# Butterfly products of the feed-forward weights on GpSimd inside the first cross-attention, biases as a last weight row, an earlier copy in the rotary attention, and a fourth lane in the second cross-attention

### Which function is being tuned?

```python
x = x + attn0(ln(x))                    # 16 heads of 8, causal, hidden 512, gelu, @ Wf + bf
x = x + xattn0(ln(x), ctx_1024, mask)   # 16 heads of 8, mask per query and key
x = x + ffn0(ln(x))                     # the butterflies, below
x = x + attn1(ln(x))                    # 16 heads of 64, rotary, causal, biases bq bk bv bo
x = x + xattn1(ln(x), ctx_1024, mask)   # 16 heads of 8, mask per key
x = x + ffn1(ln(x))                     # shared expert and 8 routed experts

# ffn0
h = jnp.einsum('bsd,dh->bsh', x, W_exp) + b_exp
h = butterfly(h, up_weights, D_HIDDEN)
h = jax.nn.gelu(h + up_bias, approximate=False)
h = butterfly(h, down_weights, D_HIDDEN)
y = jnp.einsum('bsh,hd->bsd', h, W_con) + b_con
return y + down_bias

# butterfly: 9 stages over 512 features
s = 2 ** stage
nb = dim // (2 * s)
yr = y.reshape(*lead, nb, 2, s)
a = yr[..., 0, :]
b = yr[..., 1, :]
w = weights[stage].reshape(nb, s, 2, 2)
na = w[..., 0, 0] * a + w[..., 0, 1] * b
nb2 = w[..., 1, 0] * a + w[..., 1, 1] * b
y = jnp.stack([na, nb2], axis=-2).reshape(*lead, dim)
```

### Which lines change?

The 54 butterfly operations of both sides (nine stages, two products and a sum for each side) leave the weights phase and VectorE, and become operations of GpSimd inside `cross0`, four in each step, with their stage weights loaded on SyncE's queue. The up side works on `W_exp` in place. The last normalised feature is now set to 1.0 in the feed-forward and in the rotary attention: a layer-normed row sums to zero, so the other 127 features carry it once the last weight row is subtracted from the others (`less_last`), and the bias takes the place of the last row (`last_row`). That makes the one-partition butterfly of the bias row, the bias product of each rotary projection and the bias sums of the weights phase go. The rotary attention makes both halves of `hT` ahead of the other work of the same part, and loads `woT` and the experts' weights itself. `cross1` has four lanes for three.

```diff
+            pool.memset(v["last_row"][:], 0.0).then_inc(last_zero, 1)
+            pool.wait_ge(last_zero, 1)
+            pool.memset(v["last_row"][:, P - 1:P], 1.0)
...
+            pool.tensor_copy(v["less_last"][:], v["ident"][:]).then_inc(last_zero, 1)
+            pool.wait_ge(last_zero, 2)
+            pool.affine_select(out=v["less_last"][:], in_=v["less_last"][:], compare_op=ALU.not_equal, fill=-1.0,
+                               base=1 - P, pattern=[[0, P]], channel_multiplier=1).then_inc(last_zero, 1)
+            pool.wait_ge(last_zero, 3)
+            pool.memset(v["less_last"][:, P - 1:P], 0.0)
...
-    LANES = 3
+    LANES = 4 if kind == "cross1" else 3
...
+        if masked:
+            stage_loaded = {side: several(f"{side}_loaded", WEIGHT_RING) for side in ("up", "down")}
+            stage_chain = {side: sem(f"{side}_chain") for side in ("up", "down")}
+            con_loaded, late_loaded = sem("con_loaded"), sem("late_loaded")
+
+            operation = lambda t, u: 4 * (t - 2) + (0, 2, 4, 7).index(u)
+            load_step = lambda k: 2 + (6 * (k - WEIGHT_RING + 1) + 3) // 4 if k >= WEIGHT_RING else k // 2
...
+            def load_stage(k):
+                for side in ("up", "down"):
+                    if k >= WEIGHT_RING:
+                        sp.wait_ge(stage_chain[side], STAGE * (k - WEIGHT_RING + 1))
+                    st = 8 - k if side == "down" else k
+                    of = a[f"L0_ffn_{side}_weights"][st:st + 1].rearrange("o k i j -> o (k i j)")
+                    sp.dma_start(v["w_" + side][:, k % WEIGHT_RING, :], of.to_broadcast([P, 2 * FH])).then_inc(
+                        stage_loaded[side][k % WEIGHT_RING], 16)
...
-                    if has(n - 3):
-                        sp.wait_ge(b_ready, 8 * (n - 2))
+                    if has(n - LANES):
+                        sp.wait_ge(b_ready, 8 * (n - LANES + 1))
...
+                if masked:
+                    if t == 0:
+                        sp.dma_start(v["down_even"][:], a["con_t"]).then_inc(con_loaded, 16)
+                    for k in range(9):
+                        if load_step(k) == t:
+                            load_stage(k)
+                    if t == NP:
+                        for side in ("up", "down"):
+                            sp.wait_ge(stage_chain[side], STAGE * 9)
+                        for i, name in enumerate(LATE):
+                            sp.dma_start(whole_weights(v, i), a[name]).then_inc(late_loaded, 16)
+                            for half in range(2):
+                                sp.dma_start(bias_half(v, i, half), a["L1_attn_b" + name[1]][:, half * 512:(half + 1) * 512]
+                                             ).then_inc(late_loaded, 16)
+            if masked:
+                sp.wait_ge(late_loaded, 16 * 3 * len(LATE))
...
+                    if masked and u in (0, 2, 4, 7) and 0 <= operation(t, u) < 54:
+                        k, rest_of = divmod(operation(t, u), 6)
+                        side, other = ("up", "down") if rest_of < 3 else ("down", "up")
+                        if rest_of == 3 and k == 0:
+                            pool.wait_ge(con_loaded, 16)
+                        butterfly_operation(pool, v, side, k, rest_of % 3, stage_loaded[side], stage_chain[side], stage_chain[other])
...
+            act.wait_ge(exp_ready, 1)
+            act.copy(v["L0_ffn_W_exp"][:], expb[:])
...
+            pe.matmul(expb[:], v["less_last"][:], v["L0_ffn_W_exp"][:], start=True, stop=False)
+            pe.matmul(expb[:], v["last_row"][:], v["exp_bias_row"][:], start=False, stop=True).then_inc(exp_ready, 1)
...
+WEIGHT_RING = 2
+LATE = ["wqT", "wkT", "wvT"]
+
+
+def whole_weights(v, i):
+
+
+    return v["w_up"][:, i, :] if i < 2 else v["w_down"][:, 0, :]
+
+
+def bias_half(v, i, half):
+    if i == 2:
+        return v["down_even" if half else "up_even"][0:1, :]
+    return v["w_down"][0:1, 1, half * 512:(half + 1) * 512] if i else v["products"][0:1, half, :]
+
+
+def butterfly_operation(eng, v, side, k, part, loaded, chain, other):
+
+
+    down = side == "down"
     st = 8 - k if down else k
     s = 2 ** st
-    src = tile[0:rows, k % 2, :].rearrange("p (n two s) -> p n two s", two=2, s=s)
-
-    ws = w[0:rows, k % 2, :].rearrange("p (n s i j) -> p i j n s", s=s, i=2, j=2)
-    eng.wait_ge(loaded[k % 2], 16 * (k // 2 + 1))
-    if k:
-        eng.wait_ge(chain, STAGE * k)
-    for member in range(2):
-        weight = ws[:, member, :] if down else ws[:, :, member]
-        old = src[:, :, member, :].unsqueeze(1).to_broadcast([rows, 2, FH // 2 // s, s])
-        product = tmp[0:rows, member, :].rearrange("p (n o s) -> p o n s", o=2, s=s)
-        eng.tensor_tensor(product, old, weight, ALU.mult).then_inc(chain, 1)
-    eng.wait_ge(chain, STAGE * k + 2)
-    eng.tensor_tensor(tile[0:rows, (k + 1) % 2, :], tmp[0:rows, 0, :], tmp[0:rows, 1, :], ALU.add).then_inc(chain, 1)
+    tiles, tmp, w = [v[f"{side}_even"], v[f"{side}_odd"]], v["products"], v[f"w_{side}"]
+    if part == 2:
+        eng.wait_ge(chain, STAGE * k + 2)
+        eng.tensor_tensor(tiles[(k + 1) % 2][:], tmp[:, 0, :], tmp[:, 1, :], ALU.add).then_inc(chain, 1)
+        return
+    src = tiles[k % 2][:].rearrange("p (n two s) -> p n two s", two=2, s=s)
+    ws = w[:, k % WEIGHT_RING, :].rearrange("p (n s i j) -> p i j n s", s=s, i=2, j=2)
+    if part == 0:
+        eng.wait_ge(loaded[k % WEIGHT_RING], 16 * (k // WEIGHT_RING + 1))
+        if k:
+            eng.wait_ge(chain, STAGE * k)
+        if down or k:
+            eng.wait_ge(other, STAGE * (k + 1) if down else STAGE * k)
+    weight = ws[:, part, :] if down else ws[:, :, part]
+    old = src[:, :, part, :].unsqueeze(1).to_broadcast([P, 2, FH // 2 // s, s])
+    product = tmp[:, part, :].rearrange("p (n o s) -> p o n s", o=2, s=s)
+    eng.tensor_tensor(product, old, weight, ALU.mult).then_inc(chain, 1)
...
+        down_bank = c.enter_context(nc.psum_tensor("bf_down", [P, 512], F32))
+        banks = [c.enter_context(nc.psum_tensor(f"bf_bank{i}", [P, 512], F32)) for i in range(2 * len(LATE))]
+        turned, less_done, highs, up_high = sem("turned"), sem("less_done"), sem("highs"), sem("up_high")
         block = c.enter_context(nc.Block())
...
+        halves = [(name, half) for name in LATE for half in range(2)]
+        scale = {"wqT": HD1 ** -0.5, "wkT": 1.0, "wvT": 1.0}
+
+        @block.tensor
+        def _(pe):
+            for j in range(NJ):
+                mm = pe.transpose(down_bank[:, j * P:(j + 1) * P], v["down_odd"][:, j * P:(j + 1) * P], v["ident"][:])
+            mm.then_inc(turned, 1)
+            for out, (name, half) in zip(banks, halves):
+                i, at = LATE.index(name), slice(half * 512, (half + 1) * 512)
+                pe.matmul(out[:], v["less_last"][:], whole_weights(v, i)[:, at], start=True, stop=False)
+                pe.matmul(out[:], v["last_row"][:], bias_half(v, i, half), start=False, stop=True).then_inc(less_done, 1)
 
         @block.scalar
         def _(act):
...
             act.wait_ge(turned, 1)
...
+            act.copy(v["W_down"][:], down_bank[:].rearrange("p (j d) -> p j d", j=NJ))
+            for i, (name, half) in enumerate(halves):
+                act.wait_ge(less_done, i + 1)
+                act.activation(v[name][:, 0, 4 * half:4 * half + 4, :], banks[i][:].rearrange("p (j e) -> p j e", j=4),
+                               ACT.Copy, scale=scale[name]).then_inc(highs, 1)
 
         @block.vector
         def _(dve):
...
+            dve.tensor_copy(v["W_up"][:, 0, :], v["up_odd"][:]).then_inc(up_high, 1)
             dve.wait_ge(up_high, 1)
...
+            dve.tensor_tensor(v["W_up"][:, 1, :], v["up_odd"][:], v["W_up"][:, 0, :].bitcast(F32), ALU.subtract)
+            for i, (name, half) in enumerate(halves):
+                dve.wait_ge(highs, i + 1)
+                dve.scalar_tensor_tensor(v[name][:, 1, 4 * half:4 * half + 4, :], banks[i][:].rearrange("p (j e) -> p j e", j=4),
+                                         scale[name], v[name][:, 0, 4 * half:4 * half + 4, :].bitcast(F32), ALU.mult,
+                                         ALU.subtract)
...
-                                       bias=v["up_bias"][:, j:j + 1]).then_inc(g_ready, 1)
+                                       bias=v["L0_ffn_up_bias"][:, j:j + 1]).then_inc(g_ready, 1)
...
+            dve.memset(xn[:, :, :, D - 1:D], 1.0)
...
-                        apply_ln(dve, v, xn[:, p, b:b + 1, :], t * 2 + b, ln_done)
+                        n = t * 2 + b
+                        dve.tensor_scalar(xn[:, p, b:b + 1, 0:D - 1], v["x"][:, bass.ds(n, 1), 0:D - 1],
+                                          v["rstd"][:, bass.ds(n, 1)], v["shift"][:, bass.ds(n, 1)],
+                                          ALU.mult, ALU.add).then_inc(ln_done, 1)
...
+            sp.dma_start(v["woT"][:], a["woT"]).then_inc(out_weights, 16)
```

(111 more changed lines are left out.)

30 lines of the change are left out of this document (12 added, 18 removed).

### What did one profiled run look like?

How to read it: one execution, slowest core, us unless ns; L and a number is a source line. 1 busy time by engine, 2 the same in 40 slices (tenths; PEclk the granted TensorE clock), 3 DMA queues, 4 the chain that set the end, 5 groups by cost and what they waited for, 6 DMA issues and landing times. The chain is left out here.

```text
span 1743.5 us, 44776 instructions
## 1 busy us (share of the span) xinstructions
PE 1376.9 (79%) x15998; PEld 1107.2 (64%) x15998; DVE 1168.1 (67%) x4097; ACT 799.2 (46%) x1968; POOL 779.6 (45%) x1107
## 2 busy tenths in 40 slices
PE   0698887759999920596999999999975688866998
PEld 0467666736666610494777777777753566655998
DVE  5577765556666669765877777777744576655777
ACT  1455554625555410251545555455552466553332
POOL 2877764063333156213665666666633544322000
PEclk9999999859999965698999999999996799986999
DMA  4333330044334133100000000000001444400000
GB/s 111 110 91 93 94 92 16 7 127 127 112 110 114 51 115 134 49 0 1 2 2 2 2 2 2 2 2 2 2 1 41 123 134 135 120 8 1 16 15 18
DMA packets 79947, 95.21 MB, mean 55 GB/s; under 512 B 11534, under 2 KB 71166, under 8 KB 74376
## 3 DMA queue, kind: packets, MB, share of 16 engines
q1 hardware_dynamic: 78312, 87.66, 17.7%
q10 hardware_dynamic: 1440, 4.98, 0.9%
HBM read 70.14 MB, written 21.00 MB: 52 GB/s over the span
## 5 line engine op out<-in xcount | busy, mean ns | idle before, releaser
L1255 POOL TENSOR_TENSOR rot_qk<-rot_turns 128x512 f32<-128x512 f32 x128 | 163.9, 1280 | 184.2 <-DVE rot_turns L1370 184.1
L554 ACT ACTIVATE cross_expT<-cross_scoreB 128x512 f32<-128x512 f32 x256 | 151.8, 598 | 126.6 <-PE cross_scoreB L723 124.6
L1290 ACT COPY rot_pT<-rot_turn 128x512 f32<-128x512 f32 x128 | 81.7, 639 | 226.8 <-PE rot_out L1453 221.1
L668 DVE CUSTOM_DVE_ANT_0 cross_seen<-cross_scoreA,cross_mask_q 128x128 bf16<-128x128 f32 x512 | 116.9, 287 | 81.2 <-PE cross_scoreA L723 81.0
L668 DVE CUSTOM_DVE_ANT_0 self_seen<-self_scoreA,v_causal 128x128 bf16<-128x128 f32 x512 | 113.5, 281 | 75.5 <-PE self_scoreA L723 75.5
L1246 POOL TENSOR_TENSOR rot_probs<-rot_probs,rot_inv 128x512 f32<-128x512 f32 x128 | 132.9, 1040 | 24.7 <-DVE rot_inv L1337 22.5
L1273 ACT ACTIVATE rot_probs<-rot_score,rot_negmax 128x128 f32<-128x128 f32 x512 | 142.1, 435 | 0.0
L1370 DVE TENSOR_TENSOR rot_turns<-rot_proj,v_rope_cos 128x512 f32<-128x512 f32 x128 | 88.0, 687 | 70.7 <-PE rot_proj L918 68.8
L661 DVE TENSOR_REDUCE cross_negmax<-cross_scoreA 128x4 f32<-128x512 f32 x128 | 87.7, 689 | 67.2 <-PE cross_scoreA L723 65.4
L723 PE MATMUL cross_scoreA<-cross_ks,cross_qs 125*128 125x128 bf16 x1024 | 105.1, 229 | 34.9 <-DMA cross_ks<-mask_scratch 24.9
L461 POOL TENSOR_SCALAR_AFFINE_SELECT self_expT<-self_expT 128x512 f32<-128x512 f32 x128 | 80.5, 635 | 63.6 <-ACT self_expT L554 63.4
(11 more groups left out here) (302 smaller groups left out, 4134.4 us busy)
## 6 DMA issues: line engine op xcount, KB each, us to landing
stack_scratch<-cross_part SPq DMA_DIRECT2D x32, 384.0 KB, 5.5
cross_qs<-stack_scratch SPq DMA_DIRECT2D x64, 192.0 KB
cross_ks<-stack_scratch SPq DMA_DIRECT2D x64, 192.0 KB
stack_scratch<-self_part SPq DMA_DIRECT2D x16, 384.0 KB, 4.9
self_qs<-stack_scratch SPq DMA_DIRECT2D x32, 192.0 KB
self_ks<-stack_scratch SPq DMA_DIRECT2D x32, 192.0 KB
bf_w_up<-in_L_ffn_up_weights SPq DMA_DIRECT2D x9, 512.0 KB, 3.9
bf_w_down<-in_L_ffn_down_weights ACTq DMA_DIRECT2D x9, 512.0 KB, 4.2
```

The costliest lines, as they stand in the source:

```text
L554: act.activation(expT[:, j % 4, :], scoreB[j % 2][:], ACT.Exp).then_inc(exp_done, 1)
L668: dve.tensor_tensor_reduce(seen[:, (8 * k + u) % 3, i, :], scoreA[u % 2][:, i * S:(i + 1) * S], hidden, -1.0, 3e38, ALU.add, ALU.min, to[: ...
L1255: pool.tensor_tensor(qk[:, n % 2, u % 2, u // 2], turns[:, i % 2, 0], turns[:, i % 2, 1, ::-1, :], ALU.add).then_inc(rotated, 1)
L1290: act.copy(pT[:, un % 2, :], turnb[:]).then_inc(pT_ready, 1)
```

### What were the times without the change?

| what | value |
|---|---|
| median of 3 runs | 1742.52 us |
| lowest to highest | 1740.18 to 1744.41 us |
| the profiled execution's own time | 1745.46 us |
| its span | 1743.5 us |
| PE busy | 1376.9 us (79%) |
| PEld busy | 1107.2 us (64%) |
| DVE busy | 1168.1 us (67%) |
| ACT busy | 799.2 us (46%) |
| POOL busy | 779.6 us (45%) |
| mean granted TensorE clock | 0.919 |

### Did it help?

The kernel now needs 3.5% less time.

The changed kernel takes 1682.3 us (median of 4 runs, 1676.7 to 1683.1) where the kernel before took 1742.9 us in the same comparison: a ratio of 0.9647, 95% interval 0.9623 to 0.9671. That is 60.6 us less. The forecast was 105 us less.

A forecast was written before the change was run, and what follows sets the result against it. TensorE was taken to bound the first cross-attention, and VectorE's butterflies the phase after it. Sum: 1742.5 - 77 - 25 - 8 - 12 + 17 = 1637.5, say 1638 us; range 1605 to 1680 us.

The forecast's parts named there:

- Step 1: Weights phase: W_down's turn, twelve f32 products, casts and a barrier stay, 20 us, so about 77 of 97 us go.
- Step 2: First cross-attention: GpSimd's 54 added operations fit, but come ahead of the splits and loads share the queue: 17 us more.
- Step 3: Rotary attention: 256 bias products go, at 0.12 us each 30 us of a nearly always busy engine; 25 us counted.
- Step 4: Rotary attention: the earlier copy of hT gives back 8 us of the 16.4 us the out projection waits for it.
- Step 5: Second cross-attention: the fourth lane gives back 12 us of the 24.9 us of DMA waits.

### Why was the prediction wrong: the phase went, but four stages gave less or took more?

The direction was right and the size was not: 105 us were forecast, 60.6 us came, and 1682.3 us lies above the range of 1605 to 1680 us. By stages, 7.5 us of the shortfall lie in the weights phase, 8.9 in the first cross-attention, 10 in the rotary attention, 10.3 in the second cross-attention, and 5.6 in the self attention with its gelu projection.

**The main cause of the gain** is the one that was forecast, the move of the 54 butterfly operations out of the weights phase. That phase stood alone between two barriers, with VectorE busy for 89 of 98 us and TensorE nearly idle, so what left it left the time. It went from 97.8 to 28.3 us, 69.5 us less. A second gain of 23.0 us came in the rotary attention. Against these stand 25.9 us in the first cross-attention and 5.6 us ahead of it.

**Step 1, 20 us stay in the weights phase: mis-sized, 28.3 us.** The phase is now bound by twelve f32 products of 512 columns, and they took 2.0 us each at a granted clock of 0.50, 24 us in all. The estimate of 20 us started from a price at the high level and counted on the low one for a part only. TensorE had been idle for 2.6 us across the barrier when the products began, and the clock stayed low through 24.8 us of work. In two other traces of the same code the clock rose for a part of the phase, a product took 1.05 us at 1.00, and the phase took 25.0 and 22.1 us; at the low clock throughout, it took 28.3 us in five of seven.

**Step 2, 17 us more in the first cross-attention: too small, 25.9 us.** The prediction asked whether GpSimd had room, and it had: its operations took 1.3 to 1.6 us, less than assumed. It added 17 us, without working them out, because the operations come ahead of GpSimd's splits and because the loads share a queue. The cost came in two ways, each shown by a run (four traces with the changed code of this stage lay between 302.8 and 308.1 us, so that both steps are clear of the scatter).

The first way is near to what was named, but it acts only while the pipeline fills. With the operations and their loads begun two steps later the stage was 13.5 us shorter, 11.3 of them in the first steps: at their first place the operations stood ahead of GpSimd's clearing of the keys and values and of its first splits of the maxima, for which the whole pipeline waits. It was not the loads: with eight of the nine stages cut to 16 columns and every load kept in place, 9.8 of the 12 us lost in the first steps came back.

The second way was not seen. With the operations held until VectorE had made `xn`, the normalised input of the step, the stage was 11.1 us shorter and the step fell from 16.3 to 15.18 us, what it was before. GpSimd's operations had stretched this f32 operation of VectorE, from SBUF to SBUF, from 0.31 us to up to 1.83 us (the median went from 0.34 to 0.63), and it stands on VectorE between the score operations of the step. Its longest duration is its own 0.31 us plus about one product of GpSimd, 1.5 us. The page "SBUF — State Buffer" of the Trainium skill, section "SBUF: two separate sides", says that VectorE and GpSimd share one pair of ports as an exclusive lock. By the page, GpSimd's operations take it, and so do VectorE's if they run in a two-port mode or have two inputs in SBUF; whichever starts first keeps it for the whole instruction. The trace agrees, with 1.83 us for 0.31 us. VectorE's score operations, which read PSUM, kept their duration in the same steps (285 ns for 287), and so did its statistics, which read SBUF (286 ns for 285).

The trace of before had shown the effect. In the old weights phase a sum of the same form on VectorE took 2.11 us beside GpSimd's row operations and 0.69 us while GpSimd waited for a load until 652.79:

```profile
630.76 4.70 POOL L939 TENSOR_TENSOR bf_tmp_row<-bf_row,bf_w_row 1x512 f32<-1x512 f32 x2 [3.28 <-DMA bf_w_row<-in_L_ffn_up_weights]
633.90 2.11 DVE L941 TENSOR_TENSOR bf_up<-bf_tmp 128x512 f32<-128x512 f32 x1
...
652.19 0.69 DVE L941 TENSOR_TENSOR bf_down<-bf_tmp_down 128x512 f32<-128x512 f32 x1
652.79 4.75 POOL L939 TENSOR_TENSOR bf_tmp_row<-bf_row,bf_w_row 1x512 f32<-1x512 f32 x2 [2.54 <-DMA bf_w_row<-in_L_ffn_up_weights]
```

This was read only as a price of GpSimd's operation, never as what it would do to VectorE.

**Step 3, the bias products of the rotary attention give 25 us: wrong, some 4 to 8.** The price, 0.12 us each, was the average over a bias product and the three f32 products behind it. The product after the bias product starts only 0.04 us behind it, and a pair of halves of a projection takes 0.96 us with two bias products and 0.81 without, 0.075 us for each. Even that price, 19 us for all 256, was too high, for TensorE is not the only bound of the step: 256 products put back cost 7.4 us of busy time, of which 3.0 fell into time in which TensorE had been idle, and the stage grew by 4.4 us. The median of the whole kernel grew by 7.7 us; why more than the stage is not known. With `hT` made late in both kernels, the stage without the products was 5.8 us shorter.

**Step 4, the early copy of `hT` gives 8 us: too small, 17.** `hT` is the transposed input of a step, in two parts. With both parts made at their old place and everything else kept, the stage was 17.3 us longer and the step 30.57 us for 29.05. The wait that was read, 16.4 us in which the out projection stood still for `hT`, came back as 14.9 us. It was on the step's chain in full, and halving it had no ground. Steps 3 and 4 together were 33 us in the forecast and 23.0 us in fact, with the shares the wrong way round.

**Step 5, the fourth lane of the second cross-attention gives 12 us: wrong.** The stage was 1.7 us shorter than before, but with three lanes put back in the changed kernel it took 218.0 us, where six traces with four lanes had 223.3 to 225.8. The whole kernel, 1676.9 us, could not be told from the changed one by its timed runs. Clearing a fourth lane's keys costs GpSimd 3.65 us in a step in which the pipeline fills, 14.93 us for 10.98. Of the 24.9 us of waits for loads that the prediction hoped to halve, 9.1 us was the first load of the stage, which no lane can hide. The later waits were 15.8 us before and some 10 us after, with three lanes as with four. Why they fell, and why three lanes took 225.0 us before and 218.0 us after, stays open; some of it may be scatter, as there is one trace of each.

**A cost put at nothing:** in the gelu projection two f32 products at the clock of 0.50 and a copy now stand ahead of the first gelu. They are 4.5 us of the 5.6 that the stage lost; this is read from the timelines, and no run took them away.

What is left open is about 4 us in the tail of the first cross-attention, where the last loads, a wait for the transposed maxima and a dip of the clock to 0.73 for 10 us lie together.

### What carries over to other kernels?

Work that is moved to an idle engine can be paid for on an engine beside it. Look in the trace of before for operations that are longer when the two run together, and put the moved work where none of these runs, here by one wait that gave back 11 us. Do not place it in the steps in which a pipeline fills, where that engine's own preparations are on the path: beginning two steps later gave back 13.5 us. Do not price a product by the mean of its group: 256 products at 0.12 us were to give 25 us, and putting them back cost the stage 4.4 us. Price products behind a barrier at the low clock: in the changed kernel's trace both such places ran at 0.50, and in some of the other traces they did not.

### What did the runs show of the hardware?

- An f32 operation of VectorE from SBUF to SBUF on 128x128 (a tensor times and plus values per partition) took 0.31 us alone and up to 1.83 us beside GpSimd's operations, and a sum of two SBUF inputs on 128x512 took 2.11 us for 0.69. VectorE's reads of PSUM kept 285 ns, and its statistics, a read of SBUF, 286 ns.
- A bf16 product of 256 columns ahead of an f32 one reads 0.28 us long, but the next product starts 0.04 us after it, two of them made a pair of halves 0.15 us longer, and 256 of them added 7.4 us of busy time.
- TensorE's granted clock stayed at 0.50 for the whole of a phase of 28.3 us with 24.8 us of f32 products, in five of seven traces. In the other two it was at 1.00 for a part, and a pair of records took 1.12 us for 2.08. Idle times ahead of the products were alike, 2.3 to 2.6 us, and what decides is not shown. The page "TensorE: Matmul & The Clock Gate" of the Trainium skill, section "What's actually happening", has it that the default state is throttled and that activity releases it; in this phase, in those five traces, the work did not release it, and the measurement decides.
